# Grouped-query attention with keys and values one step ahead, and two stacked normalisations from one set of statistics

### Which function is being tuned?

```python
def _layernorm(x, axis=-1, eps=1e-05):
    m = jnp.mean(x, axis=axis, keepdims=True)
    v = jnp.var(x, axis=axis, keepdims=True)
    return (x - m) / jnp.sqrt(v + eps)

def layer_norm(x, gamma, eps=1e-05):
    mu = jnp.mean(x, axis=-1, keepdims=True)
    var = jnp.var(x, axis=-1, keepdims=True)
    return (x - mu) * jax.lax.rsqrt(var + eps) * gamma

def rms(x, g):
    return x * jax.lax.rsqrt(jnp.mean(x * x, -1, keepdims=True) + EPS) * g

# second block: 8 query heads, 2 key/value heads of 128
xn = rms(hidden_states, g1)
q = (xn @ qgroup(w_q).T).reshape(B, S, H, HD).transpose(0, 2, 1, 3)
k = (xn @ qgroup(w_k).T).reshape(B, S, KVH, HD).transpose(0, 2, 1, 3)
...
```

### Which lines change?

The grouped-query stage gets a pipeline of its own, with a lead of three steps where the other stages have two. Keys and values of tile n+2 are projected, quantised, rotated and turned in step n, beside the queries and scores of n+1. The transposed input is kept in two buffers. Where two norms stand behind each other, the scale of both together is computed from the first variance v: 1/sqrt(v(1+1e-5)+1e-10). Tiles are normalised straight from X with it; the result of the first norm, needed for the residual, is written by GpSimd on the side. VectorE's wait for the constants moves behind the first statistics. In the diff, the first step is TensorE's, the second VectorE's; cut out of the second are mask, maximum and difference of the scores of n+1, then residual and statistics, then sum and reciprocal of n+1.

```diff
+        def step(n, u, on):
+            if on[1]:
+                project_q(n + 1, 1 - u, (1, 2))
+            if on[0]:
+                turn_probs(n)
+            if on[2]:
+                project_kv(n + 2, u)
+            if on[1]:
+                project_q(n + 1, 1 - u, (3, 4))
+            if on[3]:
+                turn_input(n + 3, 1 - u)
+            if on[0]:
+                values(n, u, on[1])
+            if on[1]:
+                scores(n + 1)
+            if on[0]:
+                output(n)
+            if on[2]:
+                turn_keys(n + 2)
...
+        def step(n, u, on):
+            if on[3]:
...
+                a.normalise(v, own, t, 1 - u)
+            if on[1]:
+                t = n + 1
+                for j in range(1, 5):
+                    v.wait_ge(ev["piece%d" % j].sem, ev["piece%d" % j].base + t + 1)
+                    queries[j]["dve"](v, banks[j], t, 1 - u, own).then_inc(ev["kept%d" % j].sem, 1)
+            if on[2]:
+                t = n + 2
+                v.wait_ge(ev["piece0"].sem, ev["piece0"].base + t + 1)
+                kv["dve"](v, banks[0], t, u, own).then_inc(ev["kept0"].sem, 1)
+                kv["dve_after"](v, t, own)
+            if on[1]:
...
+            if on[0]:
...
+            if on[1]:
...
...
-        def norm_to_xin():
+        def statistics_twice(ready=False):
...
             def dve(v):
...
+                v.tensor_scalar(m.rr[:, :], m.mv[:, :, 1], 1.0 + 1e-5, 1e-10, ALU.mult, ALU.add).then_inc(s_var, 1)
+                v.tensor_scalar(m.rstd[:, :], m.mv[:, :, 1], 1e-5, None, ALU.add).then_inc(s_var, 1)
+                own.restart()
+                v.wait_ge(s_rstd, k - 1)
+
+            def pool(g):
...
+                g.wait_ge(s_var, k - 1)
+                g.tensor_tensor(m.rr[:, :], m.rr[:, :], m.mhalf[:, :], ALU.pow).then_inc(s_rstd, 1)
+                g.wait_ge(s_var, k)
+                g.tensor_tensor(m.rstd[:, :], m.rstd[:, :], m.mhalf[:, :], ALU.pow).then_inc(s_rstd, 1)
+                g.tensor_tensor(y3, x3, m.mv[:, :, 0:1].to_broadcast([P, NT, D]), ALU.subtract).then_inc(s_xin, 1)
+                g.wait_ge(s_rstd, k)
+                g.wait_ge(s_xin, n - 1)
+                g.tensor_tensor(y3, y3, m.rstd[:, :].unsqueeze(2).to_broadcast([P, NT, D]), ALU.mult).then_inc(s_xin, 1)
...
-        statistics(X, m.mv, m.rstd, 1e-5)
-        norm_to_xin()
-        statistics(XIN, m.mv, m.rstd, 1e-5)
+        statistics_twice()
...
-        statistics(X, m.mv, m.rstd, 1e-5, ready=True)
-        norm_to_xin()
-        statistics(XIN, m.mv, m.rstd, 1e-5, rms=True)
+        statistics_twice(ready=True)
```

More of the change, by code:

```diff
@@ L407, in attention, with wide_attention, bk, steps @@
     return programs, counts
+def wide_attention(m, a):
+    ev = m.ev
+    used = ["xn", "x_turned", "xT", "scores", "shifted", "exped", "rinv", "probs", "p_turned", "pT", "pv", "oT", "out", "done"]
+    used += ["piece%d" % j for j in range(5)] + ["kept%d" % j for j in range(5)] + list(a.extra)
+    kv, queries = a.pieces[0], dict(enumerate(a.pieces))
+    banks = [m.PS[:, 512:1024]] + [m.RING[:, (j % 2) * 512:(j % 2) * 512 + 512] for j in range(4)]
+    PSv = m.PS[:, 0:512].rearrange("q (c p k) -> q c p k", c=4, p=2)
+    Pv = m.PROB[:, 0:512].rearrange("q (c p k) -> q c p k", c=4, p=2)
+    mx = m.mx[:, 0:8].rearrange("q (c p) -> q c p", p=2)
+    rs = m.rs[:, 0:8].rearrange("q (c p) -> q c p", p=2)
+    LEAD = 3
+    def bk(ap):
+        return ap.unsqueeze(3).to_broadcast([128, 4, 2, S])
+    def steps(eng, own, step):
+        def one(n, u, inside):
+            step(n, u, [inside or 0 <= n + k < NT for k in range(LEAD + 1)])
+            if own:
+                own.restart()
+        first, rounds = 2, (NT - LEAD - 2) // 2
+        for n in range(-LEAD, first):
+            one(n, n % 2, False)
+        with eng.Fori(0, rounds) as i:
+            for k in range(2):
+                one(2 * i + first + k, k, True)
+        for n in range(first + 2 * rounds, NT):
+            one(n, n % 2, False)
+    def pe(p):
+        def turn_input(t, w):
+            p.wait_ge(ev["xn"].sem, ev["xn"].base + t + 1)
+            if some(t):
+                p.wait_ge(ev["xT"].sem, ev["xT"].base + t)
+            p.transpose(m.TPS[:, 0:128], m.xn[:, w, :], m.ident[:, :]).then_inc(ev["x_turned"].sem, 1)
+        def project_kv(t, w):
+            p.wait_ge(ev["xT"].sem, ev["xT"].base + t + 1)
+            if some(t):
+                p.wait_ge(ev["kept0"].sem, ev["kept0"].base + t)
+            kv["pe"](p, banks[0], t, w).then_inc(ev["piece0"].sem, 1)
+        def project_q(t, w, pieces):
+            for j in pieces:
+                if j > 2:
+                    p.wait_ge(ev["kept%d" % (j - 2)].sem, ev["kept%d" % (j - 2)].base + t + 1)
+                elif some(t - 1):
+                    p.wait_ge(ev["oT"].sem, ev["oT"].base + 2 * (t - 1))
+                queries[j]["pe"](p, banks[j], t, w).then_inc(ev["piece%d" % j].sem, 1)
+        def turn_probs(t):
+            p.wait_ge(ev["probs"].sem, ev["probs"].base + t + 1)
+            if some(t):
+                p.wait_ge(ev["pT"].sem, ev["pT"].base + t)
+            for c in range(4):
+                ins = p.transpose(m.PTP[:, c * 128:(c + 1) * 128], m.PROB[:, c * 128:(c + 1) * 128], m.ident[:, :])
+            ins.then_inc(ev["p_turned"].sem, 1)
+        def turn_keys(t):
+            p.wait_ge(ev["knat"].sem, ev["knat"].base + t + 1)
+            if some(t):
+                p.wait_ge(ev["kT"].sem, ev["kT"].base + t)
+            for g in range(2):
+                ins = p.transpose(m.PTP[:, 512 + g * 128:640 + g * 128], m.KN[:, g * 128:(g + 1) * 128], m.ident[:, :])
+            ins.then_inc(ev["k_turned"].sem, 1)
+        def scores(t):
+            for w in a.q_ready:
+                p.wait_ge(ev[w].sem, ev[w].base + t + 1)
+            if some(t):
+                p.wait_ge(ev["shifted"].sem, ev["shifted"].base + t)
+            m.hold(p)
+            for c in range(4):
+                for b in range(2):
+                    ins = p.matmul(m.PS[:, (2 * c + b) * 64:(2 * c + b) * 64 + 64], m.QW[:, (4 * b + c) * P:(4 * b + c + 1) * P],
+                                   m.KT[:, c // 2, 64 * b:64 * b + 64], start=True, stop=True)
+            ins.then_inc(ev["scores"].sem, 1)
+        def values(t, u, next_too):
+            p.wait_ge(ev["pT"].sem, ev["pT"].base + t + 1)
+            p.wait_ge(ev["kept0"].sem, ev["kept0"].base + t + 1)
+            if next_too:
+                for j in (3, 4):
+                    p.wait_ge(ev["kept%d" % j].sem, ev["kept%d" % j].base + t + 2)
+            if some(t):
+                p.wait_ge(ev["oT"].sem, ev["oT"].base + 2 * t)
+            m.hold(p)
+            for k in range(2):
+                r = slice(64 * k, 64 * k + 64)
+                for g in range(2):
+                    ins = p.matmul(m.RING[:, k * 512 + g * 256:k * 512 + g * 256 + 256], m.VW[r, u, g, :],
+                                   m.PT[r, 2 * g:2 * g + 2, :], start=True, stop=True)
+                ins.then_inc(ev["pv"].sem, 1)
+        def output(t):
+            if some(t):
+                p.wait_ge(ev["done"].sem, ev["done"].base + t)
+            p.wait_ge(ev["oT"].sem, ev["oT"].base + 2 * t + 2)
+            for c in range(8):
+                ins = p.matmul(m.OPS[:, 0:128], m.OT[:, c, :], a.w_out[:, c, :], start=(c == 0), stop=(c == 7))
+            ins.then_inc(ev["out"].sem, 1)
+        def step(n, u, on):
[17 more added lines that the diff above has]
+                turn_keys(n + 2)
+        steps(p, None, step)
+    def act(s):
+        def step(n, u, on):
+            if on[0]:
+                s.wait_ge(ev["p_turned"].sem, ev["p_turned"].base + n + 1)
+                s.activation(m.PT[:, 0:4, :], m.PTP[:, 0:512].rearrange("p (c q) -> p c q", c=4), ACT.Copy)\
+                    .then_inc(ev["pT"].sem, 1)
+            if on[3]:
+                s.wait_ge(ev["x_turned"].sem, ev["x_turned"].base + n + 4)
+                s.activation(m.XT2[:, 1 - u, :], m.TPS[:, 0:128], ACT.Identity, scale=a.x_gain).then_inc(ev["xT"].sem, 1)
+            if on[0]:
+                for k in range(2):
+                    s.wait_ge(ev["pv"].sem, ev["pv"].base + 2 * n + k + 1)
+                    s.activation(m.OT[:, :, 64 * k:64 * k + 64],
+                                 m.RING[:, k * 512:k * 512 + 512].rearrange("p (c q) -> p c q", c=8), ACT.Copy)\
+                        .then_inc(ev["oT"].sem, 1)
+            if on[2]:
+                s.wait_ge(ev["k_turned"].sem, ev["k_turned"].base + n + 3)
+                s.activation(m.KT[:, 0:2, :], m.PTP[:, 512:768].rearrange("p (g k) -> p g k", g=2), ACT.Copy)\
+                    .then_inc(ev["kT"].sem, 1)
+            if on[1]:
+                s.wait_ge(ev["shifted"].sem, ev["shifted"].base + n + 2)
+                s.activation(m.PROB[:, 0:512], m.PROB[:, 0:512], ACT.Exp, scale=a.scale).then_inc(ev["exped"].sem, 1)
+        steps(s, None, step)
+    def dve(v):
```

(107 more changed lines are left out.)

### Where does the old version spend its time?

One profiled execution on the slowest core, in us unless ns is written; L12 is line 12 of the kernel. 1 busy time (PEld: TensorE's weight loads), 2 busy tenths in 40 slices (PEclk: granted clock), 3 DMA queues, 4 the chain that ended last, 5 costly groups with the idle time before them and its releaser, 6 DMA issues.

```text
span 2385.1 us, 38931 instructions
## 1 busy us (share of the span) xinstructions
PE 1731.9 (73%) x14741; PEld 1379.3 (58%) x14901; DVE 1381.1 (58%) x3035; ACT 832.5 (35%) x1650; POOL 457.9 (19%) x349
## 2 busy tenths in 40 slices
PE   3997677777667638949982848498888878759933
PEld 3886566655555536737762636276666656547722
DVE  5887677846666653346665056535553454547765
ACT  1543333331111103436650246244434444314412
POOL 1111111111111135611111623311110111012100
PEclk9998777777887858979995969699888889869956
DMA  9100000020000011120006110000000000000000
GB/s 222 29 0 0 2 0 0 1 71 0 0 0 0 0 33 38 44 82 7 6 2 121 39 48 9 1 1 0 0 0 0 0 0 0 1 7 9 4 0 18
DMA packets 74534, 47.41 MB, mean 20 GB/s; under 512 B 21655, under 2 KB 68583, under 8 KB 74183
## 3 DMA queue, kind: packets, MB, share of 16 engines
q1 hardware_dynamic: 70407, 38.37, 6.6%
q0 software_dynamic: 4032, 7.74, 1.5%
HBM read 39.08 MB, written 9.11 MB: 20 GB/s over the span
## 4 chain that ended last, share of the span: by engine, by line
PE 48%; DVE 30%; ACT 9%; issue 7%; POOL 3%; DVEq 1%; DMA 1%; SPq 1%; ACTq 0%; POOLq 0%
PE PS L2375 5%; PE RING L2375 4%; PE RING L913 3%; PE PTP L2375 3%; PE TPS L2375 3%; PE PS L191 2%; DVE rs L361 2%; PE RING L235 2%; PE OPS L252 2%; ACT work_arena L322 2%; PE OPS L2375 2%; PE OPS L1726 1%; PE RING L2774 1%; PE RING L474 1%; DVE work_arena L352 1%
## 5 line engine op out<-in xcount | busy, mean ns | idle before, releaser
L391 POOL TENSOR_TENSOR work_arena<-work_arena,rs 128x1024 f32<-128x1024 f32 (+1 forms) x64 | 109.2, 1706 | 754.4 <-DVE rs L368 582.2
L252 PE MATMUL OPS<-arena_b,work_arena 128*128 128x128 f32 x896 | 139.4, 322 | 22.3 <-ACT work_arena L306 22.3
L252 PEld LDWEIGHTS OPS<-arena_b,work_arena 128*128 128x128 f32 x896 | 129.3, 231 | 43.2 <-ACT work_arena L306 30.0
L2706 POOL TENSOR_TENSOR arena_b<-work_arena,arena_b 128x256 f32<-128x256 f32 x64 | 54.9, 884 | 477.6 <-ACT work_arena L2517 477.6
L913 PE MATMUL RING<-xT,arena_b 128*128 128x128 f32 x1024 | 138.4, 293 | 4.8 <-ACT xT L283 3.6
L913 PEld LDWEIGHTS RING<-xT,arena_b 128*128 128x128 f32 x1024 | 131.4, 208 | 8.7 <-ACT xT L283 5.4
L361 DVE TENSOR_REDUCE rs<-work_arena 128x16 f32<-128x1024 f32 (+1 forms) x64 | 69.5, 1086 | 79.3 <-ACT work_arena L322 79.3
L322 ACT ACTIVATE work_arena<-work_arena 128x1024 f32<-128x1024 f32 (+1 forms) x64 | 60.8, 950 | 136.3 <-DVE work_arena L352 133.4
L297 ACT ACTIVATE work_arena<-PTP 128x1024 f32<-128x1024 f32 (+1 forms) x64 | 58.7, 917 | 139.0 <-PE PTP L171 139.0
L146 PE MATMUL TPS<-table_ident,xn 128*128 128x128 f32 x64 | 22.0, 343 | 111.8 <-DVE xn L895 83.0
L913 PEld LDWEIGHTS RING<-xT,arena_a 128*128 128x128 f32 x512 | 75.7, 229 | 42.2 <-DVE work_arena L1222 25.6
(11 more groups left out here) (528 smaller groups left out, 4558.5 us busy)
## 6 DMA issues: line engine op xcount, KB each, us to landing
arena_a<-in_L_ffn_w SPq DMA_DIRECT2D x2, 1792.0 KB, 20.4
cx<-in_ctx SPq DMA_DIRECT2D x48, 64.0 KB, 1.8
expert_rows<-in_const_zeros SPq DMA_DIRECT2D x1, 2048.0 KB, 17.2
arena_b<-in_L_ffn_experts_inter SPq DMA_DIRECT2D x1, 2048.0 KB, 10.2
rows_by_token<-work_arena SPq DMA_DIRECT2D x2, 1024.0 KB, 5.1
work_arena<-pair_rows SPq DMA_DIRECT2D x8, 256.0 KB, 4.8
arena_a<-in_L_ffn_experts_out SPq DMA_DIRECT2D x8, 256.0 KB, 4.5
work_arena<-expert_rows SPq DMA_DIRECT2D x8, 256.0 KB, 4.5
```

Of the source, the lines that this page charges most:

```text
L252: ins = p.matmul(m.OPS[:, 0:128], l, r, start=(k == 0), stop=(k == len(mats) - 1))
L391: g.tensor_tensor(Pv, Pv, bk(rs), ALU.mult).then_inc(ev["probs"].sem, 1)
L2706: q.tensor_tensor(y.MH[:, 1, c, :], y.HG[:, c, :], y.MK[:, 1, c, :], ALU.mult)\
```

### How long did it take before?

| what | value |
|---|---|
| time, median of 3 runs | 2388.5 us (2387.65 to 2390.42) |
| profiled execution: its time, its span | 2387.37 us, 2385.1 us |
| PE, DVE, ACT, POOL busy over the span | 73%, 58%, 35%, 19% |
| 0 to 34 us (loads, both norms of the first block): PE, DVE, POOL busy; GB/s | 0, 20.86, 6.00 us; 220 |
| 34 to 236 us (first block): PE, DVE busy; granted clock | 178.41, 152.54 us; 0.97 |
| 508 to 848 us (grouped-query stage): PE, DVE, POOL busy; granted clock | 231.53, 215.07, 57.21 us; 0.80 |
| rotated keys, line 1279: first and last start, 16 times | 522.1 to 827.8 us |
| in that stage, one tile: turn probabilities (L171), key/value projection (L1229) | 0.60, 1.67 to 2.02 us |

### What did the forecast say?

The prediction took a loop through TensorE and VectorE to bound the grouped-query stage, neither engine being full. From 2388.5 us it took 45 for the loop and 10 for the start: 2333 us, range 2315 to 2353.

### Faster or slower?

Run time went down by 2.5%.

The changed kernel takes 2326.86 us (median of 4 runs, 2324.28 to 2332.83) where the kernel before, run beside it, takes 2388.07 (2387.53 to 2390.42). The ratio is 0.9745, with a 95% interval of 0.9726 to 0.9765: 61 us faster. The profiled execution of the changed kernel took 2327.1 us, with a span of 2325.3. One execution of the last experiment's kernel, 2965.14 us at a granted clock of 0.545 where the others had 0.84, is left out of its ratio.

A forecast was written before the change was run, and what follows sets the result against it.

The forecast's parts named there:

- The term for the loop: Grouped-query stage: keys' 5.1 us leave the loop, about 2 return; about 3 us per tile, some 15 tiles, 45 us.
- The part put back: Grouped-query loop: probability turning (0.60) and key/value projection (1.67 to 2.02) split the query projections; VectorE waits, about 2 us.
- The term for the start: Program start: second statistics and both tile passes leave the path; weights landing at 22 to 24 us ends last; 10 to 12 won.
- The second site: Same statistics change ahead of the grouped-query stage: wins nothing, as the first transpose waits until 507.15 for weight turning.
- The strongest way to slower: Grouped-query loop: TensorE at 1.2 GHz throughout, 25 us a tile, 4.6 more than before, about 2446 us; chance of slower 0.04.
- The clock as a rival cause: Grouped-query stage, filler run: TensorE's clock is the gain; 1.9 us a tile, about 29 us, so 2360 us; no chance given.

The follow-up runs named there:

- the last experiment's kernel: Changed kernel with the clearing of the 2048 KB buffer issued behind the second block's weights, not ahead; runs 2320.69, 2326.68, 2329.83 us; ratio to before 0.9739.
- the two other kernels with the same first block: Changed kernel with the old grouped-query pipeline put back, 2383.48 us; changed kernel with scores waiting for the next tile's keys, 2406.09 us.

### Why was the prediction right, and where a term was off?

The forecast was 2333 us (2315 to 2353), the measurement 2326.86 against 2388.07.

**The main cause.** Before, one tile of the grouped-query stage was a loop through two engines: VectorE quantised and rotated the keys (7.3 us), then waited 5.1 us while TensorE turned the keys, ScalarE copied them and TensorE formed the scores. The change computes the keys one tile ahead, and the mask now starts where the keys end, with no idle time. Over the stage VectorE's wait for the scores fell from 72.5 to 3.5 us. Keys come every 17.0 us where they came every 20.4. The stage with its statistics fell from 364.9 to 314.7 us, 50 of the 61 us. With the new pipeline alone, the normalisations put back as they were, the kernel took 2334.8 us, 53.6 us less than before. When the scores were made to wait for the next tile's keys, all else as changed, the gain was lost and more: 2406.1 us.

**The term for the loop** said 5.1 us off and about 2 us back, some 3 us a tile, 45 us in all. The mechanism was right and the sum a little low: 3.4 us a tile were won, 51 us over 15 tiles. Both of its parts were counted too large, and part of the agreement is luck, as their errors nearly cancel. The 5.1 us were read from a turn with slow scores (3.69 us); over the 16 tiles the wait was 72.5 us, 4.5 a tile, because some tiles had scores of about 2.0 us. The part put back, VectorE's wait for the second half of the query projections, measured 1.17 us in a fast turn and 2.56 us in a slow one, but 0.59 us of it had stood in the kernel before, so 0.6 and 2.0 us were new in these two.

**The term for the start** said 10 to 12 us. It was 7.3 us in the trace to the end of the first block, and with the new statistics alone the time fell by only 4.9 us, an interval that just touches zero. This is the step that was mis-sized. The first half of it held: the first transpose came 13.7 us earlier (20.60 and 34.26), limited by the landing of the block's weights, forecast for 22 to 24. What was left out is the next transfer in line: ahead of the third tile's block maxima VectorE waits for the second block's weights. In the kernel before it went on there at 71.57 us without a wait; now it arrived at 58.4 and waited 5.82 us, until 64.20. From that point the rest of the block took 165.4 to 167.3 us in each of the seven traces, so what is left of the head start is decided there. In the two other kernels with the same first block the wait was 7.76 and 8.75 us, and the block ended only 4.8 and 3.9 us earlier than before. With the clearing of a 2048 KB buffer moved behind those weights, that wait was gone and the first block ended 13.9 us earlier than before.

**The second site**, ahead of the grouped-query stage, was forecast to win nothing, and the first transpose there still waits for ScalarE's copies of the turned weights (0.71 us idle before it, the same as before).

**The strongest way to slower**, TensorE held at 1.2 GHz throughout, did not come. Over the stage the granted clock was 0.83 where it had been 0.80; this is the window of that stage in the changed kernel (columns: busy time of PE, weight loads, DVE, ACT, POOL, then granted clock, DMA share, GB/s):

```profile
491.00:781.00 290.00, 207.94 (x1296) 178.91 (x1328) 217.26 (x670) 49.17 (x97) 57.23 (x48) 0.83 0.00 0
```

Its price had been set too high as well: it counted 12.5 us of work a tile at the full clock, but the fast lengths of a tile's pieces in the traces add up to 11.4 us. Part of TensorE's work in each turn still runs at the lower of its two levels (1.2 and 2.4 GHz), and turns alternate between 16.4 and 17.7 us: in a slow one the key/value projection took 1.91 us, in the fast one behind it 1.02.

**The clock as a rival cause** is bounded, not excluded. Transposes put into the idle time of the kernel before raised the granted clock over the stage to 0.82 and cut the scores from 3.69 to 2.00 us in about every other tile, and the time stayed at 2387.5 us. In a turn of before with scores of 2.03 us, which took 18.9 us, VectorE still waited 3.15 us for them; the fast turn after takes 16.4. An estimate from these turns: had all turns of before been like that one, 1.5 us a tile (20.4 less 18.9), some 22 of the stage's 50 us, could have been had without the change, and the other 1.9 us a tile (18.9 less 17.0) not. A kernel before with the clock held up through whole turns was not run.

**Two differences not forecast** cancel nearly: in the two profiled executions the cross attention was 8.8 us shorter and everything behind the grouped-query stage 6.6 us longer, in code that the change leaves alone. Between the other kernels the same cross attention took 237.8 to 245.0 us, and what follows the grouped-query stage 1538.4 to 1542.7, so both are left as scatter. What sets it was not tried.

### What carries over to other kernels?

In a loop through two engines, add up the stretch in which the engine that bounds it waits for a round trip, and ask which input of that trip could be made one tile earlier: here 5.1 us of waiting for the scores in the turn read became none. Count what has to be done between, because it comes back as a longer wait elsewhere: 0.59 us for the query projections became 1.2 to 2.6. And when a start is shortened, look not only at the transfer that the first instruction needs but at every later one that used to be just in time.

### What did the runs show of the hardware that was not expected?

VectorE's normalisation of a tile takes 1.03 us beside GpSimd's scaling of the probabilities, where its shortest takes 0.29: it ran from 639.25 to 640.28 us, GpSimd's operation from 639.17 to 640.21. In the changed kernel the two meet in most turns of the grouped-query stage (0.56 to 1.13 us), in the kernel before in one (1.13 us, the others 0.28 to 0.45). The Trainium skill, "SBUF — State Buffer", section "Who interferes with whom", says that a VectorE operation of this kind, in the mode with two ports that it can enter, and a GpSimd operation exclude each other for a whole instruction; the trace agrees, as VectorE's ends only after GpSimd's. In the first block the same normalisation took 2.00 us at 47.59, beside a 1.90 us operation of GpSimd that began at 47.60.

A faster stretch of TensorE can be paid for by a slower one. With 1.47 us of extra transposes a tile in the kernel before, the scores ran at 2.00 us and the second half of the query projections, 8 us later, at 3.46; without them it was 3.69 and 2.07. Behind a real gap the clock fell: in the kernel whose scores were made to wait for the next keys, TensorE was idle for 6.19 us and then ran scores and output at 3.68 and 3.73 us, where the changed kernel has 2.00 for each. The Trainium skill, "TensorE: Matmul & The Clock Gate", section "HAM oscillation — how this bites in real kernels", describes a kernel in which TensorE's waits let its clock fall, so that the next stretch starts at the lower level. The run with the long gap agrees; the run with the extra transposes shows that filling one gap of a turn was not enough to keep the clock up.
